# Scans and decays in two halves of the tokens, scores read from PSUM, state terms added in the values' banks

### Which function is being tuned?

```python
pre = 15.0 * jnp.tanh((gate_in @ ifgate_w.T + ifgate_b) / 15.0)   # i and f gates, per head and token
log_fg = jax.nn.log_sigmoid(f_pre)
lf_cs = jnp.cumsum(log_fg, axis=-1)
lf = jnp.concatenate([jnp.zeros_like(lf_cs[..., :1]), lf_cs], axis=-1)
log_d = lf[..., 1:, None] - lf[..., None, 1:] + i_pre[..., None, :]
log_d = jnp.where(mask, log_d, -jnp.inf)                          # s <= t
m = jnp.max(log_d, axis=-1, keepdims=True)
d_mat = jnp.exp(log_d - m)
scores = jnp.einsum('bhtd,bhsd->bhts', q, k) * (1.0 / np.sqrt(DH))
s_mat = scores * d_mat
denom = jnp.maximum(jnp.abs(jnp.sum(s_mat, axis=-1, keepdims=True)), jnp.exp(-m)) + 5e-5
h = jnp.einsum('bhts,bhsd->bhtd', s_mat, v) / denom
h = h * jax.lax.rsqrt(jnp.mean(h * h, axis=-1, keepdims=True) + 1e-6) * gain
x = x + h          # then layernorm, relu(x @ Wq1.T + b1) @ Wq2.T + b2
```

### What does the change do?

- Sum scan, gate minus sum, maximum scan and the splits run for tokens 0 to 255 and then for 256 to 511, each half with its own signals.
- The log-sigmoid is computed as -log(1 + exp(-f)) from the exponential and the reciprocal, with a correction term, without the absolute value and the minimum.
- A decay tile now pairs head n with head n + 4; every decay gets its mask added by one product of 512 columns. The exponential goes to SBUF (`edec`) and takes the factor 1/sqrt(32) in its bias; its bank is free once the exponential is taken, and two banks rotate instead of three.
- Scores are formed by half and head pair into one bank each, just ahead of their use, and are read from PSUM by the weighing product; they are no longer copied.
- The queries' decay factors are spread over 128 rows by TensorE, multiplied into the queries by VectorE (`q_s`), and the product with the states is added on top of the values in their banks; ScalarE copies the numerators and squares them.
- The root of the head norm is one `pow` on GpSimd instead of Ln and Exp on ScalarE and three refining operations on VectorE.
- Banks are reassigned, and fewer `stay_awake` products stand in this stretch. Rounding the second weight to its three values is done in quarters, two of them earlier than before.

The diff is cut to what is new; longer runs of removed lines are left out ("..."), since the functions they belong to stand above. Eight columns of indentation are taken off inside the kernel.

```diff
-X3_BANKS = ((4, 5), (6, 2))
+X3_BANKS = ((5, 2), (6, 4))
 TWINS = NH // 2
 DECAYS = 2 * TWINS
-DECAY_BANKS = tuple((3, 7, 6)[n % 3] for n in range(DECAYS))
-EXPONENT_MASKED = (1, 2, 5, 6)
+DECAY_BANKS = tuple((3, 7)[n % 2] for n in range(DECAYS))
+SCORE_BANKS = (0, 1, 4, 5, 2, 4, 5, 2)
+VALUE_BANKS = (0, 1, 6, 4)
+OUT_BANKS = (5, 2)
...
-    mask = np.tile(np.where(s <= t, 0.0, NEG), (1, 2)).astype(np.float32)
-    causal = (s <= t).astype(np.float32)
+    mask = np.where(s <= t, 0.0, NEG).astype(np.float32)
...
+    spread = np.zeros((NH, KT, P), np.float32)
+    for h in range(NH):
+        spread[h, h // HT, h % HT * DH:(h % HT + 1) * DH] = 1.0
...
         def weighed(n):
-    i, h = n // TWINS, 2 * (n % TWINS)
-    two, hs = slice(i * HALF, (i + 1) * HALF), slice(h, h + 2)
-    return pmat[:, hs, two], sc[:, hs, two], bank[DECAY_BANKS[n]][:].rearrange("p (h t) -> p h t", h=2)
+    i, h = n // TWINS, n % TWINS
+    pair = lambda tile: tile.rearrange("p (h t) -> p h t", h=2)
+    return pmat[:, h::HT, i * HALF:(i + 1) * HALF], pair(edec[:, n]), pair(bank[SCORE_BANKS[n]][:])
...
     pool.wait_ge(s_ctx, 16)
+    pool.wait_ge(s_qn, NT)
     pool.tensor_copy(cv[:, :, :, 0:DH], ctx[:].rearrange("p t (h e) -> p t h e", h=NH))
...
+    def row_lowers(i):
+        pool.wait_ge(s_awh, 2 * i + 1)
+        pool.tensor_tensor(aw2[DH:DH + NH, i], aw[:, i * HALF:i * HALF + P], aw2[0:NH, i].bitcast(F32),
+                           ALU.subtract).then_inc(s_awl, 1)
+    row_lowers(0)
+    row_lowers(1)
+    pool.wait_ge(s_awl, 2)
+    pool.wait_ge(s_mxs, 2)
     pool.tensor_tensor(msum[:], lf[:], mx[:], ALU.add).then_inc(s_ms, 1)
+    pool.wait_ge(s_ms, 1)
     pool.wait_ge(s_en, 1)
...
+    def norm_roots(i):
+        two = slice(2 * i, 2 * i + 2)
+        pool.wait_ge(s_rms, i + 1)
+        pool.tensor_tensor(tiny[:, 7, two], tiny[:, 4, two], half[:].rearrange("p (t h) -> p t h", t=2), ALU.pow).then_inc(s_root, 1)
...
-    act.wait_ge(s_fabs, 1)
-    act.activation(fexp[:], fabs[:], ACT.Exp, scale=-1.0).then_inc(s_fexp, 1)
-    act.wait_ge(s_fexp, 1)
+    def take_off_part(n):
+        cols = slice(n * FT * D // TAKEN, (n + 1) * FT * D // TAKEN)
+        act.wait_ge(s_qc, 2)
+        return act.activation(w2q[:, cols], w2n[:, cols], ACT.Identity, bias=rounder[:])
+    act.wait_ge(s_rf, 1)
+    act.activation(fexp[:], th[:, :, NH:2 * NH], ACT.Exp, scale=2.0 * CAP, bias=shift[:, 0:1]).then_inc(s_u, 1)
+    act.wait_ge(s_u, 1)
     act.activation(fln[:], fexp[:], ACT.Ln, bias=ones[:, 0:1]).then_inc(s_fln, 1)
...
+    take_off_part(0)
+    take_off_part(1)
+    def row_uppers(i):
+        act.wait_ge(s_aw, i + 1)
+        two = aw[:, i * HALF:(i + 1) * HALF].rearrange("h (c s) -> h c s", c=2)
+        for c in range(2):
+            act.activation(aw2[2 * DH * c:2 * DH * c + NH, i], two[:, c], ACT.Copy).then_inc(s_awh, 1)
+    def decays(n):
+        act.wait_ge(s_dx, n + 1)
+        act.activation(edec[:, n], bank[DECAY_BANKS[n]][:], ACT.Exp, bias=shift[:, 1:2]).then_inc(s_ed, 1)
+    def query_rows(c):
+        return act.activation(ek[:, PAIRS + c - 1], mx[:, c * P:(c + 1) * P], ACT.Exp, scale=-1.0,
+                              bias=mx[:, c * P - 1:c * P])
+    row_uppers(0)
+    act.wait_ge(s_mxs, 1)
+    query_rows(1).then_inc(s_qk, 1)
+    decays(0)
+    row_uppers(1)
+    decays(1)
+    decays(2)
     act.wait_ge(s_mx, 1)
     for c in range(NT - 1):
         i0 = c * (c + 1) // 2
         last = act.activation(ek[:, i0:i0 + c + 1].rearrange("h c s -> h (c s)"), aw[:, 0:(c + 1) * P], ACT.Exp,
                               bias=nmx[:, c:c + 1])
     last.then_inc(s_ek, 1)
...
+    decays(3)
     act.wait_ge(s_ent, 1)
...
+    act.activation(en[:], bank[6][:, 0:PAIRS * NH].rearrange("p (n r) -> p n r", r=NH), ACT.Copy).then_inc(s_en, 1)
+    decays(4)
+    query_rows(2)
+    query_rows(3).then_inc(s_qk, 1)
     act.wait_ge(s_ms, 1)
     act.activation(ek[:, PAIRS + NT - 1:NEN].rearrange("h c s -> h (c s)"), msum[:], ACT.Exp,
-                   scale=-1.0).then_inc(s_ek, 1)
-    decays(4)
+                   scale=-1.0).then_inc(s_fl2, 1)
+    decays(5)
+    def numerators(c):
+        act.wait_ge(s_pv, c + 1)
+        source = bank[VALUE_BANKS[c]][:, 0:HV].rearrange("p (h e) -> p h e", h=NH)
+        act.activation(num[:, c], source, ACT.Copy).then_inc(s_num, 1)
+        act.activation(sq[:, c], source[:, :, 0:DH], ACT.Square).then_inc(s_sq, 1)
+    numerators(0)
+    decays(6)
     act.wait_ge(s_ent, 2)
...
+    act.activation(floor[:], bank[6][:, 0:NT * NH].rearrange("p (n r) -> p n r", r=NH), ACT.Copy, bias=DEN_EPS).then_inc(s_floor, 1)
     decays(7)
+    numerators(1)
+    take_off_part(2)
+    take_off_part(3).then_inc(s_quant, 1)
     def upper(i):
...
             act.wait_ge(s_xp, 2 * i + k + 1)
             act.activation(x3h[:, k, two], bank[X3_BANKS[i][k]][:, two], ACT.Copy).then_inc(s_xh, 1)
-    take_off(1, w2n, w2q)
+    numerators(2)
+    numerators(3)
...
+    def scores(n):
+        i, h, where = n // TWINS, n % TWINS, SCORE_BANKS[n]
+        rows = slice(h * DH, (h + 1) * DH)
+        for c in range(2):
+            t = slice(i * HALF + c * P, i * HALF + (c + 1) * P)
+            for k in range(KT):
+                last = pe.matmul(bank[where][:, (2 * k + c) * P:(2 * k + c + 1) * P], k_t[rows, k, t], q_t[rows, k, t],
+                                 start=True, stop=True, tile_position=(rows.start, 0))
+        last.then_inc(s_sc, 1)
+    def rows(src, where, c):
+        return pe.transpose(bank[where][0:NH, c * P:(c + 1) * P], src[:, c], ident[:])
     def decay(n):
...
+        i, h, where = n // TWINS, n % TWINS, bank[DECAY_BANKS[n]]
+        if n >= 2:
+            pe.wait_ge(s_ed, n - 1)
+        if n == 1:
+            pe.wait_ge(s_aw, 2)
+        pe.wait_ge(s_awl, i + 1)
+        pe.wait_ge(s_mxs, i + 1)
+        pe.matmul(where[:], identb[:], mask[:].unsqueeze(1).to_broadcast([P, 4, P]), start=True, stop=False,
+                  skip_group_check=True)
+        pe.matmul(where[:], aw2[:, i], pick[:, h::HT].unsqueeze(3).to_broadcast([P, 2, 2, P]), start=False, stop=False,
+                  skip_group_check=True)
         for e in range(2):
...
+            last = pe.matmul(where[:, e * HALF:(e + 1) * HALF], pick[:, h + e * HT, 0:1].to_broadcast([P, P]),
+                             mx2[:, i * HALF:(i + 1) * HALF], start=False, stop=True, skip_group_check=True)
         last.then_inc(s_dx, 1)
...
+    def query_decays(where, at, c0, c1):
         for k in range(KT):
...
+            to = at + k * (c1 - c0) * P
+            last = pe.matmul(bank[where][:, to:to + (c1 - c0) * P], spread[:, k],
+                             ek[:, PAIRS + c0 - 1:PAIRS + c1 - 1].rearrange("h c s -> h (c s)"), start=True, stop=True)
+        last.then_inc(s_qb, 1)
+    def states(k, where, cs, at):
+        for c in cs:
+            for j in range(c + 1):
+                to = at + (c - cs[0]) * GV
+                last = pe.matmul(bank[where][:, to:to + GV], ctx[:, j, k * P:(k + 1) * P],
+                                 vs[:, c * (c + 1) // 2 + j].rearrange("p h e -> p (h e)")[:, k * GV:(k + 1) * GV],
+                                 start=(j == 0), stop=(j == c))
+        last.then_inc(s_st, 1)
+    def values(c):
+        for n in range(TWINS):
+            wait_weighed(pe, TWINS * (c // 2) + n)
+            for h in (n, n + HT):
+                last = pe.matmul(bank[VALUE_BANKS[c]][:, h * V1:(h + 1) * V1], pmat[:, h, c * P:(c + 1) * P], cv[:, c, h],
+                                 start=(h == 0), stop=(c == 0), skip_group_check=True)
+        if c == 0:
+            last.then_inc(s_pv, 1)
+    def from_states(c):
         for k in range(KT):
...
+            last = pe.matmul(bank[VALUE_BANKS[c]][:, k * GV:(k + 1) * GV], q_s[:, k, c - 1], bd[:, k, c - 1],
+                             start=False, stop=True, skip_group_check=True)
+        last.then_inc(s_pv, 1)
     def tokens_up(i):
...
                     last.then_inc(s_xp, 1)
-    pe.wait_ge(s_rowf, 1)
-    pe.wait_ge(s_aw, 1)
-    stay_awake(10, 2)
+    pe.wait_ge(s_res, NT)
+    scores(0)
+    stay_awake(1, 7)
+    pe.wait_ge(s_gi, 1)
+    for c in range(NT):
+        last = rows(pre[:, :, 0:NH], 6, c)
+    last.then_inc(s_rowi, 1)
+    pe.wait_ge(s_lsg, 1)
+    for c in range(NT):
+        last = rows(lsg[:], (2, 7)[c // 2], c)
+        if c % 2:
+            last.then_inc(s_rowf, 1)
+    scores(1)
+    scores(2)
+    scores(3)
+    stay_awake(3, 3)
     pe.wait_ge(s_cast, 32)
     decay(0)
     decay(1)
-    pe.wait_ge(s_ek, 1)
-    remainders(0, PAIRS)
+    pe.wait_ge(s_aw, 2)
+    pe.wait_ge(s_spread, 16)
+    pe.wait_ge(s_qk, 1)
+    query_decays(6, 0, 1, 2)
+    scores(4)
     decay(2)
     decay(3)
+    pe.wait_ge(s_ek, 1)
+    pe.wait_ge(s_qs2, 1)
+    for n in range(PAIRS):
+        last = pe.transpose(bank[6][:, n * NH:(n + 1) * NH], ek[:, n], ident[0:NH, 0:NH])
+    last.then_inc(s_ent, 1)
+    decay(4)
     pe.wait_ge(s_ctx, 16)
```

(181 more changed lines are left out.)

212 lines of the change are left out of this document (26 added, 186 removed).

### What did one profiled run look like?

One profiled execution on the slowest core, in us unless ns is written; L12 is line 12 of the kernel. 1 busy time (PEld: TensorE's weight loads), 2 busy tenths in 40 slices (PEclk: granted clock), 3 DMA queues, 4 the chain that ended last, 5 costly groups with the idle time before them and its releaser, 6 DMA issues.

```text
span 124.6 us, 1885 instructions; the slowest of 8 cores (120.2 to 124.6 us)
## 1 busy us (share of the span) xinstructions
PE 114.5 (92%) x671; PEld 90.9 (73%) x675; DVE 85.3 (68%) x214; ACT 54.3 (44%) x112; POOL 33.1 (27%) x53
## 2 busy tenths in 40 slices
PE   6949999999999979998999899999997899999990
PEld 2523778778886659977379556699996889799890
DVE  4590389099539698979775788465499578974842
ACT  4200511500911597069330109275456048585960
POOL 4220026024165233222550003354120121206100
PEclk9985599999999999999996579999999555899999
DMA  3989899969820000000000000000000000000022
GB/s 103 123 249 285 304 314 320 348 142 291 158 19 5 0 0 0 5 0 0 0 3 0 0 5 3 0 0 0 5 3 0 0 0 0 0 5 0 0 84 84
DMA packets 7649, 8.90 MB, mean 71 GB/s; under 512 B 2516, under 2 KB 6358, under 8 KB 7640
## 3 DMA queue, kind: packets, MB, share of 16 engines
q1 hardware_dynamic: 7200, 8.71, 25.0%
q0 software_dynamic: 288, 0.07, 0.7%
q10 hardware_dynamic: 152, 0.01, 0.1%
HBM read 8.33 MB, written 0.52 MB: 71 GB/s over the span
## 4 chain that ended last, share of the span: by engine, by line
PE 75%; DVE 8%; DMA 6%; ACT 4%; issue 4%; SPq 1%; DVEq 1%; ACTq 0%
PE bank L792 7%; PE bank L1090 6%; PE bank L1103 6%; DMA sums<-table_sums_dram 6%; PE bank L770 6%; PE bank L715 5%; PE bank L1024 5%; PE bank L946 4%; PE bank L824 4%; PE bank L808 4%; PE bank L756 3%; PE bank L733 3%; PE bank L912 3%; PE bank L835 3%; PE bank L871 2%
## 5 line engine op out<-in xcount | busy, mean ns | idle before, releaser
L715 PE MATMUL bank<-awake 128*128 128x512 bf16 x38 | 13.0, 464 | 1.5 <-DVE awake L1135 1.2
L418 POOL TENSOR_TENSOR spec<-prod 128x256 f32<-128x256 f32 x8 | 5.8, 728 | 18.4 <-DVE prod L1229 12.4
L1024 PE MATMUL bank<-cv,pmat 128*128 128x33 f32 x64 | 9.5, 301 | 1.2 <-DVE pmat L1480 1.2
L1024 PEld LDWEIGHTS bank<-cv,pmat 128*128 128x128 f32 x64 | 9.4, 226 | 1.5 <-DVE pmat L1480 1.4
L1463 DVE TENSOR_TENSOR ffl<-ff,ffh 128x256 fp32r<-128x256 f32 x16 | 7.1, 463 | 4.0 <-ACT ff L708 3.8
L1229 DVE TENSOR_TENSOR prod<-bank,filt 128x512 f32<-128x512 f32 x8 | 5.5, 690 | 6.1 <-ACT filt L528 3.1
L705 ACT ACTIVATE ffh<-bank,b1c 128x256 fp32r<-128x256 f32 x16 | 7.8, 486 | 4.2 <-PE bank L1090 2.1
L410 POOL TENSOR_TENSOR rstd<-var,half 128x2 f32<-128x2 f32 x6 | 4.5, 758 | 17.2 <-DVE var L1148 17.2
L715 PEld LDWEIGHTS bank<-awake 128*128 128x128 bf16 x42 | 4.2, 116 | 6.7 <-issue 3.3
L1480 DVE SCALAR_TENSOR_TENSOR pmat<-bank,sc 128x512 f32<-128x512 f32 x8 | 5.5, 689 | 5.0 <-ACT bank L641 3.3
L708 ACT ACTIVATE ff<-bank,b1c 128x256 f32<-128x256 f32 x16 | 7.8, 485 | 0.0
(11 more groups left out here) (214 smaller groups left out, 276.6 us busy)
## 6 DMA issues: line engine op xcount, KB each, us to landing
w1n<-in_w_t_dram SPq DMA_DIRECT2D x1, 1024.0 KB, 17.3
w2n<-in_w_t_dram SPq DMA_DIRECT2D x1, 1024.0 KB, 19.4
win<-in_w_in_t_dram SPq DMA_DIRECT2D x1, 768.0 KB, 10.7
fwd<-table_fwd_dram SPq DMA_DIRECT2D x1, 768.0 KB, 14.5
inv<-table_inv_dram SPq DMA_DIRECT2D x1, 768.0 KB, 15.6
sums<-table_sums_dram SPq DMA_DIRECT2D x1, 514.0 KB, 7.3
res<-in_x_dram SPq DMA_DIRECT2D x2, 256.0 KB, 3.7
diffs<-table_diffs_dram SPq DMA_DIRECT2D x1, 512.0 KB, 8.8
```

The source lines that it names most:

```text
L418: pool.tensor_tensor(spec[:, g % 2, 0], m[:, 0], m[:, 1], ALU.subtract).then_inc(s_specc, 1)
L715: pe.matmul(bank[where][:], awake[:, 0:P], awake[:], start=True, stop=True)
L1024: last = pe.matmul(bank[(4, 5, 6, 2)[c]][:, h * V1:(h + 1) * V1], pmat[:, h, c * P:(c + 1) * P], cv[:, c, h], start=True, stop=True)
```

### How fast was the old version?

| | before |
|---|---|
| time, median of 3 runs | 127.09 us (126.37 to 127.63) |
| the profiled execution, its own time | 126.44 us |
| its span on the slowest core (core 2) | 124.6 us |
| TensorE products, busy | 114.5 us (92%) |
| VectorE busy | 85.3 us (68%) |
| ScalarE busy | 54.3 us (44%) |
| GpSimd busy | 33.1 us (27%) |
| granted TensorE clock, 74 to 94 us | 1.00 |
| granted TensorE clock, 66 to 70 and 70 to 74 us | 0.52, 0.62 |
| granted TensorE clock, 98 to 106 us | 0.50 |

### What did the forecast say?

One long dependency with TensorE almost always busy was taken as the bound; 5 us earlier decays and some 1.5 us of VectorE work saved, less added work and waits, left about 4 us: 122.8 us, 120.2 to 126.2 in 8 of 10.

### Faster or slower?

Slower: a run takes 14.1% more time than it did.

| | before | changed |
|---|---|---|
| time, median of 4 runs each | 127.28 us (126.37 to 127.63) | 144.97 us (144.42 to 146.06) |
| ratio | | 1.141, interval 1.132 to 1.151 |
| the profiled execution, its own time | 126.44 us | 146.06 us |
| its span, slowest core | 124.6 us (core 2) | 144.3 us (core 1) |
| mean granted clock of that core | 0.902 | 0.809 |

The change made the kernel 17.7 us slower. In some executions of every kernel here, the one before too, single cores or a die keep the lower clock longer and the time is some per cent longer, so the ranges are given beside the medians. The page of the changed kernel, slowest core: engines, then the span in 40 slices of 3.6 us.

The account below looks back on a forecast made before the run.

Parts of the forecast that it names:

- First decays can start 5 us earlier or more: Scans ahead of the decays: half scans and an earlier logarithm let the first decays start at least 5 us sooner.
- 1.5 us of added TensorE work (masks and spreading products), 0.5 us for scores between: Behind the first decay: wider masks and four spreading products cost 1.5 us together, values waiting for scores maybe 0.5 us.
- About 4 us remain at the first feed-forward product: Start of the feed-forward part: about 4 us of the savings should remain, so it starts near 97.5 us.
- The strongest way to the other side: half clock, 129 us: Rival: TensorE at half clock between 74 and 95 us, several us longer, 129 us; slower by over 1% had 0.09.
- Behind it little changes: After the first feed-forward product: little changes; that part's first 4.6 us may shrink or stay.

### Why the time went up by 17.7 us where 4.5 us less were forecast

**The main cause is TensorE's clock.** In the changed kernel, whose scans and decays run in two halves and whose scores are formed just ahead of use, the granted clock of the slowest core is 0.50 from 69 to 120 us, the lower of its two levels (1.2 GHz, 1.00 being 2.4 GHz); before, it was 1.00 from 73 to 96 us. The same sixteen value instructions took 1.71 us at full clock and 3.25 us at half clock. The stretch from the first decay to the first feed-forward product grew from 21.5 to 45.3 us (to 40.2 to 41.3 us on the other seven cores, where the clock came back for 7 to 10 us in all). With 40 further filler products, whose result nobody reads, that held the clock up nearly throughout, and the 6.3 us of the 29 among them that stand in this stretch taken off, it took about 28.6 us. So some 16.7 of the 23.8 us added are the half clock; that number is worked out, not timed alone. Timed are two things. With the score products paired as before, 18 further filler products, pure extra work (and two waits moved ahead), brought the kernel from 12.2 to 5.5 us over the kernel before (138.2 to 131.7 us). And with the pairing alone, in one execution of one program, two cores took 127.0 and 127.9 us at a mean clock of 0.916 and 0.907, and the other six 134.0 to 135.8 us at 0.836 to 0.874; the stretch took 32.3 and 33.1 us on the two and 39.8 to 40.3 us on the six.

**Why the clock stays down.** Two things of the diff bear on it. The fillers behind the gate rows, the products that turn the gates into rows of heads, went from 20 to 3, and the score products, which ran in pairs over different rows of the array, now run one after the other in the same rows. Putting the pairs back gave 5.5 us, and on the slowest core it cut the time at half clock from 55 to 44 us (twice the missing share of the mean clock, 0.191 and 0.163, times the spans of 144.3 and 135.7 us). Cutting the fillers in the kernel before from 20 to 3 gave 126.5 us once and 131.6 to 132.4 us three times, against 124.1 to 126.9: some 6 us at most. In the traced execution the clock came back by itself by about 84 us, while the decays ran. Which products among the new ones keep it down was not tried one by one; that part is open. The Trainium skill, "TensorE: Matmul & The Clock Gate", section "What's actually happening", says that the throttled state is the default and that activity releases it. The two levels agree with this trace (0.50 and 1.00). That a busy TensorE is enough does not: it was busy 5.00 of 5.00 us in window after window and stayed at 0.50, while a core of the kernel with pairs and 18 fillers kept 1.00 with 4.47 of 5.00 us busy; where the two differ, the measurement decides.

**Point by point.**

- "First decays can start 5 us earlier or more": right. They started at 75.2 us instead of 80.1. The half scans took 0.68 us instead of 1.21 for a whole one, and the first half was split at 72.6 us (forecast: 73). The second half, forecast for 76 us, came at 78.7, since its parts on ScalarE stand behind the first exponential, for which VectorE waits 3.1 us. No run isolated that wait.
- "1.5 us of added TensorE work (masks and spreading products), 0.5 us for scores between": mis-sized, the second error. At nearly full clock the stretch is about 7.1 us longer than before. Four score tiles, 32 instructions, moved behind the first decay; at 102 to 123 ns each they are 3.3 to 3.9 us. The masks cost 0.22 us a tile where a half-size one cost 0.12 (0.8 us for eight), the spreading products 0.64 and 1.06 us. These add up to 5.8 to 6.4 us of the 7.1; the rest is not attributed, nor is the gain that the kernel before would have had at full clock in the last 5 of its 21.5 us, which ran at half clock. The sum left out that the scores had stood in time that the scans gave away for free, and that in one row group they overlap less. The Trainium skill, "TensorE: Matmul & The Clock Gate", section "The mechanism" of Part 3, states that weight loads overlap with running products only where the row group differs; the pace of 68 ns in alternating groups and 102 to 123 ns otherwise agrees, though the banks alternated too.
- "About 4 us remain at the first feed-forward product": wrong even without the clock. 4.9 us gained ahead of the first decay against 7.1 us lost behind it make some 2 us more. With the pairs and 18 fillers, one core kept full clock through the whole stretch; it took 28.0 us there instead of 21.5 and started the first feed-forward product at 102.7 us, 1.0 us later than before. The best variant (pairs, 18 fillers, and the root of the head norm by Ln and Exp again) still took 130.8 us against 126.2; in it 14 of the fillers stand behind the first decay, some 3 us, and the clock is low once more for 6 to 7 us on most cores.
- "The strongest way to the other side: half clock, 129 us": the right mechanism with the wrong price, and all slower outcomes together were given 0.09. I took it for several us over twenty; on the slowest core it lasted 50 us, since the longer products stretch the very stretch in which the clock is low, and it cost some 16.7 us. The step that failed first is this one: the sum put the half clock at nothing and was made with durations at full clock, while the diff removed 17 of the 20 products that stood there for the clock.
- "Behind it little changes": right in the sum (23.8 us against 23.0), by two errors that cancel. The first twenty feed-forward products now ran at full clock (2.5 us, 4.6 before), and the root of the second half, 2.91 us on GpSimd, came onto the chain. With the power undone, beside pairs and 18 fillers, this part took 22.2 to 22.5 us instead of 23.7 to 24.2.

Behind the first decay the removed VectorE and ScalarE work (VectorE 85.3 to 79.7 us busy) shows no gain: both engines wait for TensorE, VectorE's weighing alone for 10.1 us.

### What carries over to other kernels?

Products whose result nobody reads are part of the timing: when a change removes or moves them, or replaces wide or overlapping products by serial ones, redo the sum once at half clock, for the whole stretch and not for a part of it. Read the clock column beside the busy column, and count instructions per window, since an engine at half clock looks just as busy. Look at all cores, since the same program can keep the clock on one and lose it on another. In this case fillers paid where the engine idles: 18, in good part there and beside paired scores, were worth 6.7 us, while 40 spread over the path of the changed kernel raised the clock as much and gave 0.3 us.

### What did the hardware show that was not expected?

- On the slowest core of the changed kernel TensorE stayed at half clock for 50 us while the profile shows it busy for over 90% of that time and never idle for more than 0.7 us. On the seven others the clock came back once or twice, for about 7 and about 3 us, and fell again.
- With the pairing alone the cores of one execution fell into two groups, 127.0 and 127.9 us, and 134.0 to 135.8 us, by when their clock fell for the decays and values: at 89 and 92 us on the two, between 79 and 82 us on the six.
- The power of 128x16 elements on GpSimd took 2.91 us, while that of 128x2 elements took 0.74 us.
